# Where the first half of the scores for the shift stands in a batch: two batches of a quad, or all four

**Profiler page.** One profiled execution on the slowest core, in us unless ns is written; L12 is line 12 of the kernel. 1 busy time (PEld: TensorE's weight loads), 2 busy tenths in 40 slices (PEclk: granted clock), 3 DMA queues, 4 the chain that ended last, 5 costly groups with the idle time before them and its releaser, 6 DMA issues.

```text
span 227.5 us, 7124 instructions
## 1 busy us (share of the span) xinstructions
PE 214.7 (94%) x2778; PEld 152.8 (67%) x2778; DVE 175.9 (77%) x466; ACT 150.5 (66%) x252; POOL 54.7 (24%) x64
## 2 busy tenths in 40 slices
PE   7999999999999999999999998888889999999994
PEld 7775655665665575566566564555578899999994
DVE  7687787878787877878787867887885887778572
ACT  5424776687667776668757765576699857866640
POOL 7469501201020120120120000096120422012232
PEclk9999999999999999999999999999999999999999
DMA  6545262123115023212211211000000011111013
GB/s 154 133 123 150 85 196 55 44 94 95 37 62 135 23 72 92 54 62 66 49 52 49 46 33 67 0 4 3 0 3 0 3 46 49 46 46 48 3 48 92
DMA packets 19377, 13.77 MB, mean 61 GB/s; under 512 B 2944, under 2 KB 17176, under 8 KB 19352
## 3 DMA queue, kind: packets, MB, share of 16 engines
q1 hardware_dynamic: 18616, 12.77, 19.7%
q10 hardware_dynamic: 736, 0.66, 1.2%
HBM read 4.88 MB, written 2.10 MB: 31 GB/s over the span
## 4 chain that ended last, share of the span: by engine, by line
PE 82%; DVE 13%; issue 4%; POOL 0%; DVEq 0%; ACT 0%; POOLq 0%
PE ps_o L696 13%; PE ps_q L896 11%; PE ps_k L675 10%; PE ps_q L667 10%; DVE neg_max L952 6%; PE ps_o L703 4%; PE ps_q L624 4%; PE ps_k L790 3%; PE ps_k L791 3%; PE ps_o L881 3%; PE ps_p L659 3%; PE ps_p L654 3%; PE ps_p L651 2%; PE ps_k L688 2%; PE ps_p L647 2%
## 5 line engine op out<-in xcount | busy, mean ns | idle before, releaser
L562 ACT ACTIVATE probs<-ps_k,exp_bias_quad 120x1024 f32<-120x1024 f32 x64 | 68.5, 1111 | 36.5 <-PE ps_k L688 36.5
L952 DVE TENSOR_REDUCE neg_max<-ps_q 128x8 bf16<-128x960 f32 x62 | 71.5, 1153 | 18.1 <-PE ps_q L667 17.6
L696 PE MATMUL ps_o<-probs,v_blocks 120*32 120x128 f32 x1024 | 34.6, 276 | 4.1 <-DVE att L964 4.1
L696 PEld LDWEIGHTS ps_o<-probs,v_blocks 120*32 120x32 f32 x1024 | 26.0, 109 | 18.0 <-DVE att L964 16.8
L675 PE MATMUL ps_k<-q_diag,k_all 32*120 32x512 f32 x256 | 36.3, 636 | 0.0
L667 PE MATMUL ps_q<-k_rows,q_pairs 64*128 64x480 f32 x124 | 29.9, 478 | 1.5 <-DVE neg_max L952 1.3
L896 PE MATMUL ps_q<-wd_t,act_h 128*128 128x128 f32 x224 | 27.9, 278 | 0.0
L896 PEld LDWEIGHTS ps_q<-wd_t,act_h 128*128 128x128 f32 x224 | 26.2, 192 | 0.1
L688 PEld LDWEIGHTS ps_k<-max_rows,row_of 4*120 4x120 bf16 x512 | 13.1, 128 | 16.4 <-issue 12.9
L597 ACT ACTIVATE act_h<-ps_k 128x512 f32<-128x512 f32 x32 | 16.5, 605 | 9.9 <-PE ps_k L791 9.9
L393 POOL TENSOR_TENSOR rstd<-var_eps,minus_half 128x4 f32<-128x4 f32 x8 | 8.2, 1027 | 53.2 <-DVE var_eps L941 53.2
(11 more groups left out here) (144 smaller groups left out, 330.8 us busy)
## 6 DMA issues: line engine op xcount, KB each, us to landing
xs<-in_x SPq DMA_DIRECT2D x8, 256.0 KB, 3.4
context_in<-in_ctx SPq DMA_DIRECT2D x8, 240.0 KB, 3.7
k_rows<-k_all SPq DMA_DIRECT2D x64, 30.0 KB, 1.9
q_diag<-q_all SPq DMA_DIRECT2D x29, 64.0 KB, 1.9
q_pairs<-q_all SPq DMA_DIRECT2D x14, 128.0 KB
out<-xs SPq DMA_DIRECT2D x7, 256.0 KB, 2.3
q_pairs<-q_all ACTq DMA_DIRECT2D x2, 128.0 KB
wu_raw<-in_L_ffn_w_up SPq DMA_DIRECT2D x1, 256.0 KB, 3.2
```

The costliest lines, as they stand in the source:

```text
L562: act.activation(probs[b % 2][:, 2 * u:2 * u + 2].rearrange("p r n s -> p (r n s)"), ps_k[0:KV, u * 1024:(u + 1) * 1024], ACT.Exp, bias=ex ...
L696: mm = pe.matmul(ps_o[32 * j:32 * j + 32, u * S:(u + 1) * S], v_blocks[par][:, b, h, :], probs[b % 2][:, h // R, h % R, :], start=(a == 0) ...
L952: dve.tensor_reduce(neg_max[b % 2][:, 2 * u:2 * u + 2, 0:R], banks.rearrange("p (r c) -> p r c", r=2)[:, :, 0:R * KV] .rearrange("p r (n k ...
```

**Timings so far.**

| | before |
|---|---|
| time, median of 3 (lowest to highest) | 229.11 us (228.86 to 229.41) |
| the profiled execution's own time | 229.33 us |
| its span | 227.5 us |
| TensorE matmul busy | 214.7 us (94%) |
| TensorE weight load busy | 152.8 us (67%) |
| VectorE busy | 175.9 us (77%) |
| ScalarE busy | 150.5 us (66%) |
| granted TensorE clock | 9 tenths or more in all 40 slices |
| chain that ended last, by engine | PE 82%, DVE 13%, issue 4% |

**Task.**

```python
scores = jnp.einsum('bhqd,bhkd->bhqk', Q, K) / scale
scores = jnp.where(mask == 0, -jnp.inf, scores)
attn = jax.nn.softmax(scores, axis=-1)
out = jnp.einsum('bhqk,bhkd->bhqd', attn, V)
...
x = x + jnp.tanh(g_xattn[0]) * attention(_layernorm(x), ctx_1024, ...)
x = x + jnp.tanh(g_ffn[0]) * ffn(_layernorm(x), w_up, w_down)
```

**Modification.**

`early_query` names the batches of a quad in which TensorE issues the first half of the query scores ahead of `turn_back` (otherwise it comes behind `turn_back` and the task, just ahead of the products), and in which VectorE adds the residual behind the maximum of that half (otherwise ahead of it). It held batches 1 and 2; now it holds all four.

```diff
-        early_query = (1, 2)
+        early_query = tuple(range(NB))
```

**Forecast.** TensorE was taken to bound the first six quads and VectorE the last. The terms 1.4 + 1.65 + 0.4 - 0.7 + 0.1 = 2.85 us slower gave 231.9 us, range 230.4 to 233.1 us.

**Outcome.** New time over old: 1.0145, so slower.

The changed kernel takes 232.45 us (232.14 to 232.91), the kernel before 229.22 us beside it; the ratio is 1.0145, with a 95% interval of 1.0122 to 1.0167. That is 3.2 us slower.

The account below looks back on a forecast made before the run.

Parts of the forecast that it names:

- the loss in batch 0: Batch 0, first six quads: 0.44 us of transposes cover 0.67 us, so TensorE stands 0.23 us longer, 1.4 us in all.
- the gain in the last quads: Seventh quad: residual (0.29 us) and two matmuls (0.43 us) leave the path, 0.7 us less; the eighth loses about 0.1 us.
- TensorE itself was the chain that ended last in the first six quads: Attention of the first six quads: TensorE bounds the time nearly without gaps, and the change removes no instruction.
- Batch 3, forecast: Batch 3: nothing covers VectorE's finish; 0.33 us later in five quads (1.65 us), the full 0.41 us in the sixth.
- the maximum would start no earlier: Maximum on VectorE: it stands behind finish, so the residual moved behind it only makes up the delay.
- No gain from it in the first six quads: First six quads: CT and VP stand behind the products, TensorE doesn't wait for that maximum, so nothing is won back.
- The way to a faster time that the forecast named: First quads: VectorE lags enough that finish comes no later, bubbles stay away; about 227.5 us; faster by over 0.2%: 0.09.

**Why the prediction was right.**

The forecast was 231.9 us, 2.8 us slower; the kernel took 232.45 us, 3.2 us slower. The direction and the mechanism held; two terms were sized too small, in opposite directions: the loss in batch 0 and the gain in the last quads.

The main cause of the outcome: in batches 0 and 3 the two query matmuls (0.41 us) had filled the time in which VectorE divides the turned output, for which the products wait. Ahead of turn_back they fill nothing, and TensorE stands. Its standing ahead of the products grew from 4.1 to 8.3 us, with TensorE's busy time the same. With TensorE's order alone changed the kernel took 233.63 us against 229.18 before; with VectorE's alone, 228.60. When another task of TensorE, the V projection, was put into the uncovered place in batch 3, the changed kernel went from 232.45 to 226.93 us, and TensorE no longer stood there; 1.1 of these 5.5 us is the projection itself, six times 0.87 us there instead of 1.06 us behind the products.

That no work was added and that TensorE itself was the chain that ended last in the first six quads, nearly without gaps: right. Busy time stayed within 0.3 us, and the one stand ahead of the products was the 0.34 us (0.39 us in the sixth quad) of batch 3, which the forecast counted.

Batch 0, forecast 0.23 us in each of six quads, 1.4 us: the mechanism was right, the size too small. It gave 0.31 to 0.39 us, 2.0 us in six quads. The gap in time is the forecast one, 0.67 us of VectorE and its hand-overs less 0.44 us of transposes. The forecast left out what products cost after a stand: in the chain they take 1.08 us from a standing TensorE and 1.01 us in a running one. That is 0.4 of the 0.6 us that this term missed. Most of the rest is in the first and the third quad, where the hand-over from VectorE took 0.12 us instead of 0.04 and TensorE stood 0.31 and 0.32 us instead of 0.24; why it did so there is not shown. "TensorE: Matmul & The Clock Gate" of the Trainium skill, section "Part 2: What happens when you issue a matmul", says that back-to-back matmuls overlap the drain of one with the fill of the next, and that an isolated one cannot hide it; the 0.07 us agree with that in kind.

Batch 3, forecast 0.33 us in five quads and 0.41 in the sixth: measured 0.32 to 0.34 and 0.41. Here TensorE had stood before too, so that the refill was paid already, and only VectorE's lateness had to be taken off. With the change in batch 3 alone the kernel took 230.75 us, 1.6 us more.

That the maximum would start no earlier: right within 0.1 us in batch 0, but not in batch 3. There it started 0.11 to 0.40 us earlier in the first four quads, counted from the products ahead of it (in the fourth at 99.29 instead of 97.42, with a lag of 2.04 us ahead of it). No gain from it in the first six quads: right, since TensorE did not wait for that maximum. VectorE's new order alone won 0.33 and 0.29 us in the last two quads and nothing ahead of them.

The last quads, forecast to give back 0.7 us in the seventh and lose 0.1 us in the eighth: the gain was forecast too small by some 0.2 us. Batch 0 of the seventh gave 0.27 us. Batch 3 gave 0.39 us ahead of the products and 0.26 us more behind them (the lag is 3.06 us at these products and 2.80 us at the next turn_back, which starts at 159.68 instead of 156.88), where 0.43 us was forecast. The eighth quad lost the 0.1 us of the forecast: from that 2.80 us to the 2.91 us at the last products. It is the difference of 0.41 us more standing ahead of the products of its batch 0 and 0.3 us won behind them, where the residual left the chain; the forecast gave the number without this working. In the seventh quad's batch 3 the forecast let the two matmuls leave the chain and kept the maximum on it. But query matmuls, maximum and hand-overs left it together, 0.43 + 0.02 + 1.17 + 0.04 = 1.66 us, and products and turned maxima, 1.04 + 0.06 = 1.10 us, took their place, 0.56 us less; 0.07 us of refill behind the wait went too.

The loss in batch 0 was 0.6 us larger than forecast and the gain in the last quads 0.2 us larger; together that is the 0.4 us between forecast and measurement (3.2 against 2.8).

The way to a faster time that the forecast named, VectorE so late in the first quads that finish comes no later: not so. In batch 3 of the first five quads, the only place in the first six quads where VectorE was still busy with other work when turn_back ended (the reciprocal began 0.12 us later), VectorE now waits 0.24 us for turn_back.

**What to carry to other kernels.**

Independent matmuls between the one that another engine waits for and the one that waits for its answer are cover. Before moving them, compare what stays in between with the round trip (here 0.67 us), and count batch by batch: the early order left no gap where a projection of 0.81 us or more stood in between, and cost 0.3 to 0.4 us where 0.44 us or nothing did. Where cover is missing, look for a task elsewhere in the step that can take the place: moving one into batch 3 made both orders faster than the kernel before (226.93 and 227.30 us against 229.1 to 229.2). Once it was in, the early order was the better one in batch 3, by 0.26 us in each, since it started the maximum in time. Between the two kernels as a whole nothing is shown: the intervals of their ratios to the kernel before overlap (0.9862 to 0.9921 and 0.9899 to 0.9941), as the early order still costs in batch 0. The early order in batches 1 to 3 with the V projection moved was not run. By the 1.7 us between the change in all batches (232.45 us) and in batch 3 alone (230.75 us) an estimate gives it about 225.2 us. "Perfetto Trace Analysis" of the Trainium skill, section "Optimization Strategies", advises, when TensorE is idle waiting for other engines, to "optimize those engines that are blocking the critical path"; here no instruction of VectorE became faster, and the wait in batch 3 still went.

**What the runs showed of the hardware.**

The same eight matmul passes of the V projection took 1.06 us of the chain behind the products and the turned maxima, and 0.87 us behind turn_back. The weight loads of the two places, from the timelines of TensorE's weight loads, of the changed kernel and of the one with VP moved:

```profile
100.50 0.94 PEld L658 LDWEIGHTS ps_p<-w_t,context_t 128*120 128x120 f32 x8 [0.16 <-issue]
```

```profile
95.79 0.95 PEld L658 LDWEIGHTS ps_p<-w_t,context_t 128*120 128x120 f32 x8
```

Behind the turned maxima the first load begins 0.16 us late and the first matmul with it, behind turn_back it runs under the matmuls ahead of it (95.62 to 96.06). One load is 0.18 us long, about the 0.19 us that VP lost. That the load could not be hidden behind the 32-column matmuls of the maxima is argued from these rows, not tested.

The start of the program varied by more than some of the terms did: with the same instructions ahead, the first products began at 28.24 us in one profiled execution and at 27.66 in another. Differences of 0.3 us between the spans of single executions therefore say nothing; differences from batch to batch repeated within 0.1 us, with one exception of 0.26 us (the second quad of the kernel before with the V projection moved).
